# Picking 4 of 28 gathered columns by matmul in the dot-attention pass of a graph network

**Trace summary.** How to read it: one execution, slowest core, us unless ns; L and a number is a source line. 1 busy time by engine, 2 the same in 40 slices (tenths; PEclk the granted TensorE clock), 3 DMA queues, 4 the chain that set the end, 5 groups by cost and what they waited for, 6 DMA issues and landing times. The chain is left out here.

```text
span 14092.3 us, 89270 instructions
## 1 busy us (share of the span) xinstructions
PE 5689.4 (40%) x22821; PEld 4606.4 (33%) x22821; DVE 6629.7 (47%) x11654; ACT 4772.8 (34%) x5279; POOL 7938.8 (56%) x7808
## 2 busy tenths in 40 slices
PE   5443355546564655566466630001111322232222
PEld 5333344435444544455355430001110211121111
DVE  5333344434443444344444444543544466646666
ACT  0011144434443443344344422221322234424442
POOL 7888754444544444545444456666665555555553
PEclk7555577768776777677677765555555555556565
DMA  5333322212221221122123333332333344434442
GB/s 154 36 36 33 57 50 51 49 38 56 52 51 34 53 54 49 38 52 56 43 67 83 89 80 99 107 107 80 117 111 105 113 134 145 135 96 145 135 144 82
DMA packets 692681, 1133.38 MB, mean 80 GB/s; under 512 B 402473, under 2 KB 467302, under 8 KB 684918
## 3 DMA queue, kind: packets, MB, share of 16 engines
q0 software_dynamic: 362432, 381.85, 15.5%
q1 hardware_dynamic: 266240, 401.54, 8.7%
q10 hardware_dynamic: 63926, 349.09, 6.1%
HBM read 676.06 MB, written 468.68 MB: 81 GB/s over the span
## 5 line engine op out<-in xcount | busy, mean ns | idle before, releaser
L926 POOL DMA_INDIRECT turned<-d_t,idx x6020 | 5684.1, 944 | 4751.8 <-DVE wide L1334 2850.6
L1067 PE MATMUL banks<-pair,hot 128*128 128x462 f32 x14504 | 3663.4, 403 | 2217.8 <-issue 1974.7
L1067 PEld LDWEIGHTS banks<-pair,hot 128*128 128x128 f32 x14504 | 2983.6, 207 | 2896.7 <-issue 2304.8
L1153 DVE TENSOR_TENSOR wide<-banks,member 128x462 f32<-128x462 f32 x1036 | 617.1, 635 | 2865.2 <-remote 2242.8
L1038 ACT COPY wide<-wide 128x924 f32<-128x924 f32 (+1 forms) x252 | 489.9, 1944 | 2845.2 <-DVE wide L1354 2594.2
L650 POOL DMA_INDIRECT d_acc<-work,idx x784 | 1238.4, 1580 | 263.0 <-issue 233.2
L722 ACT ACTIVATE hot<-keys,row 128x896 fp32r<-128x896 f32 x1036 | 983.4, 1030 | 605.2 <-PE banks L1067 312.6
L1354 DVE TENSOR_TENSOR_SCAN wide<-banks,wide 128x224 f32<-128x224 f32 (+1 forms) x1008 | 1024.1, 1079 | 25.3 <-DVE wide L1348 10.9
L1101 PE MATMUL banks<-ident,wide 128*128 128x128 f32 x588 | 160.8, 418 | 1792.2 <-issue 960.9
L1334 DVE TENSOR_TENSOR wide<-turned,banks 128x1792 f32<-128x1792 f32 x252 | 857.1, 3401 | 0.0
L733 ACT ACTIVATE hot<-hot 128x2688 fp32r<-128x2688 f32 (+1 forms) x296 | 817.1, 2808 | 0.6
(11 more groups left out here) (296 smaller groups left out, 8373.9 us busy)
## 6 DMA issues: line engine op xcount, KB each, us to landing
d_e<-wide ACTq DMA_DIRECT2D x168, 924.0 KB
turned<-d_t,idx POOLq DMA_INDIRECT x6020
d_e<-wide ACTq DMA_DIRECT2D x84, 1008.0 KB
wide<-d_b SPq DMA_DIRECT2D x60, 1344.0 KB
keys<-d_key SPq DMA_DIRECT2D x153, 448.0 KB
wide<-d_b SPq DMA_DIRECT2D x60, 896.0 KB
d_b<-wide SPq DMA_DIRECT2D x28, 1344.0 KB
wide<-d_edge SPq DMA_DIRECT2D x84, 448.0 KB
```

Source lines behind the costliest of these rows:

```text
L926: gp.indirect_dma_start(rows[:, b, k, :], None, table[:, :], offset(idx[:, b, k:k + 1])).then_inc(s["gathered"][b], 16)
L1067: mm = nc.tensor.matmul(ps_cols[i], hot[:, place, i, j, :], flat(g.pair[:, part, j]), start=(j, part) == (0, 0), stop=(j, part) == (SETS - ...
L1153: nc.vector.tensor_tensor(found[:, i - i0], ps_cols[i].rearrange("p (w c) -> p w c", c=SET), mid(member[:, i], TW), ALU.mult).then_inc(pic ...
```

**Old kernel.**

| | before |
|---|---|
| time, median of 3 | 14111.7 us (14109.85 to 14117.77) |
| the profiled execution's own time | 14094.27 us |
| its span | 14092.3 us |
| TensorE busy | 5689.4 us (40%) |
| VectorE busy | 6629.7 us (47%) |
| ScalarE busy | 4772.8 us (34%) |
| GpSimd busy | 7938.8 us (56%) |

**Computes.**

```python
def _L2_gnn_ref(feat, src, dst, Wq, bq, Wk, bk, Wf, bf):   # the dot pass
    q = feat @ Wq + bq
    k = feat @ Wk + bk
    f = feat @ Wf + bf
    e = jnp.sum(k[src] * q[dst], axis=-1)
    e = jax.nn.leaky_relu(e, negative_slope=NEG_SLOPE)
    emax = jax.ops.segment_max(e, dst, num_segments=N)
    emax = jnp.where(jnp.isfinite(emax), emax, 0.0)
    ez = jnp.exp(e - emax[dst])
    denom = jax.ops.segment_sum(ez, dst, num_segments=N)
    a = ez / denom[dst]
    return jax.ops.segment_sum(f[src] * a[:, None], dst, num_segments=N)

x = _layernorm(x + L0(...)); x = _layernorm(x + L1_five_gat_layers(...))
x = _layernorm(x + L2(x, src, dst, ...)); x = _layernorm(x + L3(...))
```

**Patch.** In the dot pass GpSimd gathers 24 columns of a chunk, and TensorE picks the other 4. The table (128 values a node) is split into `pair` in SBUF by VectorE during the node stage, from a ring of three `kf` tiles that also feeds the store to HBM. A column is 28 matmuls of 448 columns into two PSUM banks; two columns fit at a time, and a third waits until VectorE has taken the first. VectorE takes a column in two instructions (product with the set's mask, sum) at three places of its chunk, into the row buffer of the next chunk. ScalarE makes the one-hots in halves of two columns, one in the middle and one at the end of a chunk. The products of the pass and the picked column lie in `proj`, and `b_rows` and the sums of the node stage in `g.h`. The parts of the gat passes that it touches are rewritten without another order.

```diff
-COLS = {"gat": 7}
+COLS = {"gat": 7, "dot": 4}
 PICKED = max(COLS.values())
+HALF = D
+KF = 2 * D
+KF_RING = 3
...
+        self.wide = kind == "dot"
...
+        if self.wide:
+            self.hot = ph.sbuf("hot", [P, 2, X // 2, SETS, P], F32R)
+            self.pair = ph.sbuf("pair", [P, 2, SETS, KF, SET], F32R)
+        else:
+            self.hot = ph.sbuf("hot", [P, 2, X, SETS, P], F32R)
+            self.pair = g.pair
...
+def half_hots(nc, g, act, pk, n, m, first=False):
+
+    if not first:
+        act.wait_ge(pk.s["cols_done"], pk.X * (n - 2) + 2 * (m + 1))
+    act.wait_ge(pk.s["keys_loaded"], 16 * n)
+    for j in range(SETS):
+        last = nc.scalar.activation(pk.hot[:, m, :, j, :], pk.keys[:, 2 * m:2 * m + 2, :], ACT.Abs,
+                                    bias=g.row[:, j * SET:j * SET + 1], scale=-1.0)
+    last.then_inc(pk.s["hot_link"], 1)
+    act.wait_ge(pk.s["hot_link"], 2 * (n - 1) + m + 1)
+    part = pk.hot[:, m].rearrange("p x s e -> p (x s e)")
+    nc.scalar.activation(part, part, ACT.Relu, bias=1.0, scale=-1.0).then_inc(pk.s["hot_made"], 1)
...
+def split_set(nc, g, v, pk, j, heads, part):
 
     link = Link(v, pk.s["pair_link"], j)
-    part = g.proj[:, j * SET:(j + 1) * SET, :]
     link(nc.vector.tensor_scalar(heads.bitcast(I32), part.bitcast(I32), HIGH, None, ALU.bitwise_and))
-    nc.vector.tensor_copy(g.pair[:, 0, j].rearrange("p w c -> p c w"), heads)
-    nc.vector.tensor_tensor(g.pair[:, 1, j].rearrange("p w c -> p c w"), part, heads,
+    nc.vector.tensor_copy(pk.pair[:, 0, j].rearrange("p w c -> p c w"), heads)
+    nc.vector.tensor_tensor(pk.pair[:, 1, j].rearrange("p w c -> p c w"), part, heads,
...
+    dot = kind == "dot"
+    if dot:
+        b_rows = g.h[:, 0:K, :]
+        lent = views(flat(g.proj[:]), dict(prod=[P, K, D], found=[P, KF, SET]))
+        prod, found = lent["prod"], lent["found"]
+    else:
+        b_rows, prod = tiles["b_rows"], tiles["prod"]
...
+            ps_cols = [banks[:, 2 * (i % 2):2 * (i % 2) + 2, 0:SET * HALF] for i in range(X)]
...
+        if dot:
+            half_hots(nc, g, act, pk, 2, 0)
...
+            if dot and (more or b == 0):
+                half_hots(nc, g, act, pk, chunk + 2, 1)
...
+            if dot and more:
+                half_hots(nc, g, act, pk, chunk + 3, 0)
...
+        def wide_columns(n, first=False):
+
+            for i in range(X):
+                pe.wait_ge(picks["hot_made"], 2 * (n - 1) + i // 2 + 1)
+                if not first or i >= 2:
+                    pe.wait_ge(picks["cols_taken"], X * (n - 1) + i - 1)
+                for h in range(2):
+                    for j in range(SETS):
+                        for part in range(2):
+                            mm = nc.tensor.matmul(ps_cols[i][:, h], hot[:, i // 2, i % 2, j, :],
+                                                  flat(pk.pair[:, part, j, h * HALF:(h + 1) * HALF, :]),
+                                                  start=(j, part) == (0, 0), stop=(j, part) == (SETS - 1, 1))
+                mm.then_inc(picks["cols_done"], 1)
+
+        if dot:
+            pe.wait_ge(picks["pairs_made"], SETS)
+            wide_columns(1, True)
+            with pe.Fori(0, LOOPS - 1) as t:
+                for b in range(2):
+                    wide_columns(2 * t + b + 2)
+            wide_columns(CHUNKS)
+            pe.wait_ge(picks["cols_taken"], X * CHUNKS)
...
+        def wide_take(n, buf, i, link):
+
+            if i == 0:
+                link(nc.vector.tensor_tensor(member[:], mid(g.iota[:, 0:SET], X),
+                                             bc(g.in_set[:, n + AT - 1, PICKED - X:], SET), ALU.is_equal))
+            v.wait_ge(picks["cols_done"], X * (n - 1) + i + 1)
+            nc.vector.tensor_tensor(found.rearrange("p (h w) c -> p h w c", h=2),
+                                    ps_cols[i].rearrange("p h (w c) -> p h w c", c=SET),
+                                    member[:, i].unsqueeze(1).unsqueeze(1).to_broadcast([P, 2, HALF, SET]),
+                                    ALU.mult).then_inc(picks["cols_taken"], 1)
+            v.wait_ge(picks["cols_taken"], X * (n - 1) + i + 1)
+            link(nc.vector.tensor_reduce(rows[:, buf, KG + i, :], found, AX.X, ALU.add))
...
                     link(nc.vector.scalar_tensor_tensor(logits[:, 0], logits[:, 0], 0.2, logits[:, 0],
                                                         ALU.mult, ALU.max))
+                if dot and (more or b == 0):
+                    wide_take(chunk + 2, 1 - b, 0, link)
...
+            if dot and (more or b == 0):
+                wide_take(chunk + 2, 1 - b, 1, link)
...
-            if X and (more or b == 0):
+            if dot and (more or b == 0):
+                wide_take(chunk + 2, 1 - b, 2, link)
+                wide_take(chunk + 2, 1 - b, 3, link)
+            elif X and (more or b == 0):
...
+    if lent:
+        tiles.update(tmp=[P, GC, KF], out=[P, C, out_w - KF], kf=[P, KF_RING, GC, KF])
+        del tiles["agg"]
...
+    agg = g.h if lent else tiles["agg"]
...
+                if lent and f1 <= KF:
+                    sp.dma_start(table_rows(d)[:, c0:c1, :], kf[:, j % KF_RING, :, f0:f1]).then_inc(s[f"kf{j % KF_RING}"], 16)
+                else:
+                    sp.dma_start(table_rows(d)[:, c0:c1, :],
+                                 out[:, c0:c1, f0 - at_out:f1 - at_out]).then_inc(s["tabled"], 16)
...
-            split_set(nc, g, v, pk, j, heads)
-
+            part = kf[:, j % KF_RING] if lent else g.proj[:, slice(*groups[j]), :]
+            split_set(nc, g, v, pk, j, heads, part)
+
+        late = 1 if norm else 0
         finish(0)
         for j in range(NG):
...
-        if pk is not None and summing:
-            for j in range(NG):
+            if pk is not None and gat and j >= late:
+                split(j - late)
+        if pk is not None:
+            for j in range(0 if summing else NG - late, NG):
                 split(j)
 
     def turned_rows(step, j):
@@ -1645,6 +1756,10 @@
...
+            if lent and j >= KF_RING:
+                act.wait_ge(s[f"kf{j % KF_RING}"], 16 * (j // KF_RING))
+                act.wait_ge(pk.s["pairs_made"], j - KF_RING + 1)
...
+                if lent:
+                    result = ps_out[:, k, 0:(k1 - k0) * out_w].rearrange("p (c w) -> p c w", w=out_w)
+                    nc.scalar.copy(kf[:, j % KF_RING, k0:k1, :], result[:, :, 0:KF])
+                    nc.scalar.copy(out[:, j * GC + k0:j * GC + k1, :], result[:, :, KF:]).then_inc(s["result_copied"], 1)
+                    continue
...
-            layer(nc, g, dict(kind="gat", rows=g.x, bias=a["b_skip"], renew=True, weights=a["l2_w"], extra=True,
-                              out_w=3 * D, tables=[(g.d_t128, 0, 2 * D), (g.d_q64, 2 * D, 3 * D)],
-                              spread=(g.d_b64, 2 * D, 3 * D), seed=(g.d_q64, D)), dict(kind="dot", a=a))
+          layer(nc, g, dict(kind="gat", rows=g.x, bias=a["b_skip"], renew=True, lent=True, weights=a["l2_w"], extra=True,
+                            out_w=3 * D, tables=[(g.d_t128, 0, 2 * D), (g.d_q64, 2 * D, 3 * D)],
+                            spread=(g.d_b64, 2 * D, 3 * D), seed=(g.d_q64, D)), dict(kind="dot", a=a, ahead=0))
```

More of the change, by code:

```diff
@@ L677, in edge_tiles @@
     X = COLS.get(kind, 0)
-    H = NH if kind == "multi" else 1
+    multi_kind = kind == "multi"
+    H = NH if multi_kind else 1
     R = D + 2 * H
@@ L682, in edge_tiles @@
     EW = DE if kind == "multi" else 1
-    tiles = dict(b_rows=[P, K, BW], b_f=[P, 2, BW, K], values=[P, 2, R, K], state=[P, K, R],
-                 prod=[P, K, D if kind != "gat" else 1], e_rows=[P, 2, K, EW],
+    tiles = dict(b_f=[P, 2, BW, K], values=[P, 2, R, K], state=[P, K, R], e_rows=[P, 2, K, EW],
                  e_T=[P, K // 4 if kind == "multi" else 1, P], sq=[P, K, EW],
@@ L689, in edge_tiles @@
         tiles.update(em_rows=[P, 1, K, EW], em_out=[P, K, EW])
-    if X:
+    if kind != "dot":
+        tiles.update(b_rows=[P, K, BW], prod=[P, K, D if multi_kind else 1])
+    if kind == "gat":
         tiles.update(found=[P, max(EARLY, X - EARLY), TW, SET])
@@ L695, with __init__ @@
 class Picks:
-    def __init__(self, nc, ph, kind, ahead):
+    def __init__(self, nc, g, ph, kind, ahead):
         X = self.X = COLS[kind]
         self.ahead, self.first = ahead, AHEAD - ahead
+        self.wide = kind == "dot"
         self.s = ph.signals("hot_link hot_made keys_loaded cols_done cols_taken pair_link pairs_made", prefix="pick_")
@@ L703, in __init__ @@
         self.member = ph.sbuf("member", [P, X, SET])
-        self.hot = ph.sbuf("hot", [P, 2, X, SETS, P], F32R)
+        if self.wide:
[4 more added lines that the diff above has]
+            self.pair = g.pair
 def step_keys(g, X, step):
-    return g.d_key[bass.ds((step - 1) * X * P, X * P)].partition_broadcast(P)
+    return g.d_key[bass.ds(((step - 1) * PICKED + PICKED - X) * P, X * P)].partition_broadcast(P)
 def load_first_keys(nc, g, sp, pk):
@@ L734, in one_hots_end @@
```

(111 more changed lines are left out.)

**Estimate beforehand.** It took each dot chunk as 20 us of VectorE then nearly the whole gather, some 48 us: +9.5 us on 28 chunks, +266 us, plus 30 us of node stage, giving 14410 us, range 14030 to 14640 us.

**Effect.** The edit cost 3.3% of the run time.

| | before | after |
|---|---|---|
| time, median of 8 | 14112.77 us (14102.31 to 14129.02) | 14583.29 us (14549.77 to 14620.01) |
| ratio, 95% interval | | 1.0333 (1.0316 to 1.0350): slower by 470.5 us |
| the profiled execution's own time | 14094.27 us | 14631.66 us |

A forecast was written before the change was run, and what follows sets the result against it.

The forecast's parts named there:

- two terms: Dot pass chunk, some 48 us (+266 us on 28 chunks), and longer node stage with first four columns, +30 us.
- That GpSimd paces the chunk before: Dot pass before: 28 gathers of 1.25 us, 34.9 us of a 38.5 us chunk, plus occasional waits for VectorE.
- the 5 us a chunk: Dot pass: gain per chunk if TensorE keeps its fast pace through gathers and VectorE's 33.5 us bounds the chunk.
- That matmuls under gathers are dear: Dot pass, 112 new matmuls a chunk: a matmul that must run under gathers is ten times dearer, read from gat pass.
- That columns 2 and 3 are released with the next row of gathers and wait for it: Middle of a dot chunk: columns released just when the buffer is freed and GpSimd starts its next 30 us of gathers.
- The chunk: 20 us of VectorE and then "nearly the whole gather", 48 us: Dot pass chunk: VectorE's work up to the release, then nearly the whole gather; +9.5 us on 28 chunks, +266 us.
- its second term: Dot pass chunk: nearly the whole gather, after 20 us of VectorE's work, put at 28 us of the 48 us.
- The node stage, +30 us: Ahead of the dot pass: the longer node stage, with table split and first four columns, adds an estimated 30 us.
- The prediction's own mechanism: Dot pass: picked columns released as a row of gathers starts have dear matmuls and wait through nearly the whole row.
- The strongest other side: Dot pass: TensorE keeps its fast pace through gathers, VectorE's 33.5 us bounds a chunk, time near 14000 us; faster 0.18.
- the 33.5 of the sum: Dot pass: upper end of VectorE's chain, 20 us of present work plus four added takes and other added work.
- The half clock: Gat pass reading: granted clock of 0.50 in stretches with two or three matmuls in 4 us, against 21 without gathers.

**Why the prediction was right in its direction and cause, and too small in two terms.**

The main cause of the 470 us: while GpSimd issues a chunk's row of indirect gathers, TensorE's picked columns (0 to 3 of each chunk) do not reach VectorE in time. Columns 2 and 3 of a chunk are released by ScalarE's one-hots 2.1 us after the product that frees the row buffer and so starts the next 24 gathers; VectorE gets column 3 only 4.3 us after the last of them, and GpSimd can't gather again before VectorE has gone on. What should overlap runs in turn, and a chunk takes 55.0 us instead of 39.4. With the gathers left out and all of the change's work kept, a chunk took 36.9 us; with 12 gathers 40.7 us; with 24 gathers of 16 bytes a row 55.0 us; with 24 gathers and two matmuls a column 37.6 us.

The prediction was 14410 us, 300 us above before; it came out 470 us above.

- **That GpSimd paces the chunk before** (28 gathers, 34.9 us, in a chunk of 38.5 us). Only in part. A chunk was 39.4 us, and 34.9 us of it are gathers; but 18 of 27 chunks took 40 to 46 us, and with four gathers fewer and almost no matmuls a chunk still took 37.6 us. In the long chunks VectorE pauses 1 to 3.4 us between its own instructions, and GpSimd waits for it. So there was less to win than the 5 us a chunk that the prediction gave for a TensorE that keeps its pace: 1.8 us.
- **That matmuls under gathers are dear.** Right in kind. The size, ten times, was read from record counts in 4 us and did not hold: columns 2 and 3 together took 32.7 us beside the gathers from release to VectorE's start on the second, and 14.5 us without, 2.2 times. The records even misled here: all 56 matmuls have records that are over 14.3 us after the release, at full pace for the most part, and VectorE gets the second column 18 us later. The reading that counts is the start of the instruction that waits for the result. The Trainium skill, "Perfetto Trace Analysis", section "Summary: the profiler window per engine type", lists what an engine's record leaves out, the passing on of the semaphore among it; here the take after the records shows a hidden tail of that kind or a matmul that ran later than its record, and no run tells these two apart.
- **That columns 2 and 3 are released with the next row of gathers and wait for it.** Right, and shown: with the next row of gathers held back until these columns were done, they came after 8.1 and 13.7 us in a chunk in which no other row ran beside them, and the wait moved to column 0, at 18.3 us.
- **The chunk: 20 us of VectorE and then "nearly the whole gather", 48 us.** This step failed in its second term. VectorE's part was 20.9 us; the other part, put at 28 us, was 34.8 us: 0.8 us until the first gather, all 24 gathers (29.7 us), and 4.3 us more until column 3 arrives. Hence +15.6 us a chunk in place of +9.5, and +422.5 us over 27 intervals in place of +266.
- **The node stage, +30 us.** It was +67 us. About 19 us of it remain with two matmuls a column, which keeps the split of the table; the other 48 us are the first columns, for the third of which VectorE waits 56.6 us beside a row of 48 gathers. The prediction's own mechanism applied there as well, and it had not been counted.
- **The strongest other side: near 14000 us, if TensorE kept its pace.** Its condition does not hold beside the gathers, and its sum was too hopeful. Leaving the gathers out gave 14015.7 us and taking nearly all matmuls out 13998.4 us, one run each, on a chip where the kernel before took 14065.9: 50 and 67 us less, not 112. That both lie near 14000 is luck of that chip. A chunk took 36.9 and 37.6 us in them and not the 33.5 of the sum; without gathers VectorE still waited 4.0 and 3.6 us for two columns in the chunk whose rows were read, and the longer stretch ahead (267.5 us against 199.4) took back all that the chunks gained.

The half clock was a small part: the granted clock is 0.50 at the start of columns 2 and 3, with 12 matmuls in 4 us, and 1.00 a few us later, with 21. Without gathers these 56 matmuls took 14.5 us, and 56 at the pace of 21 in 4 us would be 10.7 us; at most 3.8 us a chunk. The Trainium skill, "TensorE: Matmul & The Clock Gate", section "Back-to-back issue gap", has a formula for the gap of an isolated matmul, by which one of 448 columns takes, as an estimate, 373 ns on the half clock and 189 ns on the full one. By these counts the trace has about 0.33 us, somewhat less, and 0.19 us, which agrees.

What stays open: by what means gathers hold TensorE's columns up. That it comes with the number of gathers and not with their bytes, and that it falls on the columns beside the gathers, is shown; whether the matmuls themselves run late or only the news of their end does is not. One trace leans to the news: in the kernel with two matmuls a column, a VectorE scan that waits only for VectorE's own copy before it starts 3.4 us behind that copy beside one row of gathers and at once beside the next, and TensorE has no part in that wait. But such pauses come beside some rows only, while in the kernel after column 3 is held up beside every row of 24, so the two are not shown to be one thing.

**What to carry to other kernels.**

Before work is moved from GpSimd's gathers to TensorE, see at which moment the new matmuls are released: if it is the moment at which the next row of gathers starts, the two can run in turn, and the period is then, as here, the consumer's work plus the whole row plus a tail. A bound on the gain is cheap to get beforehand from a variant in which the new work is nearly free: here 49 us less 19 us of added node stage, read stage by stage, was all that could be won. Judge a matmul's cost beside gathers by when its consumer starts, not by its own record.

**What the runs showed of the hardware that was not expected.**

- A row of gathers costs TensorE's columns the same with 16 bytes a row as with 512 (55.0 us a chunk in both); its length is what counts, 1.2 us a chunk for each gather between 12 and 24.
- Two matmuls a column pass beside 24 gathers without a visible hold-up of the mean (37.6 us a chunk), and 28 matmuls a column do not: it is not a fixed delay until the row ends.
- Of 27 chunks of the kernel before 18 take 40 to 46 us and 8 take 25 to 31 us, with pauses of about 1 to 3.2 us between VectorE's own instructions in the long ones. By the code such an instruction waits only for VectorE's own one before it; why that takes so long beside some rows of gathers was not tried.
- The longest hold-up was ahead of the first chunk: beside 48 gathers in a row VectorE waited 56.6 us for a column, whose matmuls' records had ended 59.5 us before it came.
